# Last stage of a graph network layer: rings of six slots instead of four, aggregate loads from GpSimd's queue

## The chip, the cores and the metric

One core of a Trainium2 chip runs the whole program as one launch. The metric is the device time of that execution in microseconds (us), lower is better. The engines are TensorE (PE), VectorE (DVE), ScalarE (ACT), GpSimd (POOL) and SyncE (SP); DMAs are issued from the instruction queues of SP, ACT and POOL and carried out by 16 DMA engines.

## The reference

x has 100,000 rows of 256 values (float32, 102.4 MB); 25,000 edges (src, dst) with a weight, sorted by dst.

```python
# first layer, h = x
agg = segment_sum(h[src], dst, N)
t   = relu(batchnorm(((1 + eps) * h + agg) @ W1 + b1))
out = relu(batchnorm(t @ W2 + b2 + h))          # u = t @ W2 + b2 + h below
x   = layernorm(x + out)
# second layer
agg2 = segment_sum(edge_weight * (x @ LW.T)[dst], src, N)
x    = layernorm(x + agg2)
```

batchnorm takes mean and variance over all 100,000 rows, layernorm over the 256 values of a row.

## The kernel before

It runs in five stages, each a block in which the five engines follow their own programs and meet through semaphores; between two stages all engines wait for each other. (1) The first layer's aggregation: indirect gathers and accumulating indirect adds. (2) A pass over x and agg in blocks of 512 rows for the statistics of the first batchnorm. (3) The two products, also by 512 rows; it stores u (`ubuf`) and sums up the statistics of the second batchnorm. (4) The message stage: 98 groups of 256 edges; their rows of u and x are gathered, normalized, weighted, multiplied with LW and added to `agg2` by indirect DMAs from POOL's queue. (5) The last stage, which makes the output; the change lies there.

The last stage goes over the rows in 98 blocks (0 to 97) of 1024 rows (the last has 672), 128 partitions with EG = 8 rows each, so that a tile is 1 MB and 8 KB long in a partition. For a block b it loads u, x and agg2 and stores the output, four transfers of 1 MB. Three rings of tiles hold them: `un` (u), `xn` (x, in which x + relu(...) is built), `an` (agg2, in which the result is built and from which it is stored). Each ring has EBUF = 4 slots, slot s = b mod EBUF. `over` (line 50) writes out some steps at either end and makes a hardware loop of EBUF steps of the rest.

What each engine does for a block, in order:

- PE, `step` (L1268): `turn(b, 0)`, `back(b-1, 1)`, `turn(b, 1)`, `back(b, 0)`. `turn` (L1246) waits for the load of u and transposes half of the block (L1253) to PSUM (`ut`); `back` (L1257) waits for ACT's relu and transposes back (L1264) to PSUM (`wr`).
- ACT, `step` (L1317): `relu(b+1, 0)` (batchnorm and relu from `ut` to `wt`, L1288), `store(b-4)` (issues the output's DMA from ACT's queue, L1308), `scaled(b-1)` (first layernorm's scale, 8 operations, L1313), `deviation(b, 0)` (L1296, L1297), `relu(b+1, 1)`, `result(b-3)` (second layernorm, 8 operations, L1302), `deviation(b-2, 1)`. The first four blocks are written out by hand (L1327 to L1336).
- DVE, `step` (L1427): two `add_x` (L1402) for b, statistics of b (L1407), `add_agg(b-2)` (L1419) and statistics of b-2, with the small operations of `inverse` (L1371 to L1389) for blocks b-1 and b-3 in between.
- POOL does nothing.

SP issues all loads from one queue, in order, each behind its wait. `load(b)` (L1233) is: wait until block b-4 is turned (`e_ut`), load u(b); wait until add_agg(b-4) is done (`e_v`, L1237), load x(b) (L1238); then `load_agg(b-2)` (L1228): wait until the store of block b-6 has landed (`e_stored`, L1230), load agg2 of block b-2 (L1231). The loads of u and x for the first EBUF = 4 blocks are issued in the message stage (L943 to L949), one block ahead of every six of its last 24 groups, between SP's loads of `rx` (L940).

Of the kernel before, what the change touches and what calls it, by code (L numbers as in the profile page):

```python
# [16 lines left out]
XPRE = 8  # L17
ERING = 4
EG = 8
EBUF = 4  # L20
KA = 4
AROWS = 4
ASUMS = 24
# [26 lines left out]
def over(eng, lo, hi, unroll, step):  # L50

    first = max(lo, 2 * unroll)
    n = (hi - first) // unroll
    if n < 2:
        first, n = hi, 0
    for b in range(lo, first):
        step(b, b % unroll, b // unroll)  # L60
    if n:
        with eng.Fori(0, n) as i:
            for s in range(unroll):
                b = first + s
                step(i * unroll + b, b % unroll, i + b // unroll)
    for b in range(first + n * unroll, hi):
        step(b, b % unroll, b // unroll)
# [21 lines left out]
def block_of(views, b, P):  # L89
    full, tail = views  # L90
    return full[bass.ds(b, 1)].rearrange("a p d -> (a p) d") if P == 128 else tail


def gnn(nc, x, src, dst, ew, W1, b1, g1, bt1, W2, b2, g2, bt2, eps_gin, LW, out):
    sh = Shapes(x.shape[0], x.shape[1], W1.shape[1], src.shape[0])
    N, D, H, E, C, NG, NB, TP = sh.N, sh.D, sh.H, sh.E, sh.C, sh.NG, sh.NB, sh.TP
    KD, KH, NE, TE, NA = sh.KD, sh.KH, sh.NE, sh.TE, sh.NA
# [7 lines left out]
    xve, agg2ve, uve, outve = (row_blocks(t, sh, EG) for t in (x, agg2, ubuf, out))  # L105
    whole = ExitStack()
    with whole:
# [108 lines left out]
        with ph, nc.Block() as block:  # L216
            @block.sync
            def _(sp):
                sp.wait_ge(idx_cleared, 5)
                load_edges(sp, gsrc, src, idx_loaded)  # L220
                load_edges(sp, key_i[:, 0, :], dst, idx_loaded)
                load_edges(sp, key_i[:, 1, :], src, idx2_loaded)
                load_edges(sp, gdst, dst, idx2_loaded)
                load_edges(sp, wgt, ew, idx2_loaded)
                sp.wait_ge(consts_made, 1)

                def zero(z, slot, use):
                    sp.dma_start(agg_z[bass.ds(z, 1)].rearrange("a p r -> (a p) r"), zrows[:, :]).then_inc(table_zeroed, 16)

                over(sp, 0, sh.NZ, RING, zero)  # L230
                sp.wait_ge(table_zeroed, 16 * sh.NZ)
                for s in range(XPRE):
                    sp.wait_ge(sums_ready, NA - 2 * XPRE + 2 * s)
                    sp.dma_start(xb[s][:, :, :].rearrange("p g d -> p (g d)"), block_of(xv, s, 128)).then_inc(x_loaded[s], 16)
# [656 lines left out]
        un = [sb(f"un{s}", [128, EG, D], f32, next_ph) for s in range(EBUF)]  # L891
        xn = [sb(f"xn{s}", [128, EG, D], f32, next_ph) for s in range(EBUF)]
        un_loaded = [sem(f"un_loaded{s}") for s in range(EBUF)]
        xn_loaded = [sem(f"xn_loaded{s}") for s in range(EBUF)]
# [325 lines left out]
        def sweep(eng, step, lo=0):  # L1220

            over(eng, lo, NE, EBUF, lambda b, s, u: step(b, s, u, 128))
            step(NE, NE % EBUF, NE // EBUF, TE)

        with ph, nc.Block() as block:
            @block.sync
            def _(sp):
                def load_agg(b, s, u, P):  # L1228
                    if not isinstance(b, int) or b >= EBUF:
                        sp.wait_ge(e_stored[s], u * 16)  # L1230
                    sp.dma_start(an[s][0:P].rearrange("p g d -> p (g d)"), block_of(agg2ve, b, P)).then_inc(e_al[s], 16)  # L1231

                def load(b, s, u, P):  # L1233
                    if not isinstance(b, int) or b >= EBUF:
                        sp.wait_ge(e_ut, b * 2 - 2 * EBUF + 2)
                        sp.dma_start(un[s][0:P].rearrange("p g d -> p (g d)"), block_of(uve, b, P)).then_inc(un_loaded[s], 16)
                        sp.wait_ge(e_v, b * 2 - 2 * EBUF + 2)  # L1237
                        sp.dma_start(xn[s][0:P].rearrange("p g d -> p (g d)"), block_of(xve, b, P)).then_inc(xn_loaded[s], 16)  # L1238
                    load_agg(b - 2, (s - 2) % EBUF, u + (s - 2) // EBUF, 128)
                sweep(sp, load, 2)  # L1240
                load_agg(NE - 1, (NE - 1) % EBUF, (NE - 1) // EBUF, 128)
                load_agg(NE, NE % EBUF, NE // EBUF, TE)

            @block.tensor
            def _(pe):
# [33 lines left out]
            @block.scalar  # L1279
            def _(act):  # L1280
                def relu(b, half, P):

                    h2 = b * 2 + half
                    n = 4 * P
                    act.wait_ge(e_ut, h2 + 1)
                    after(act, e_wr, h2 - 1)
                    for h in range(KD):
                        last = nc.scalar.activation(wt[half][:, h, 0:n], ut[half][:, h * 512:h * 512 + n], ACT.Relu,  # L1288
                                                    bias=cols2[:, KD + h:KD + h + 1], scale=cols2[:, h:h + 1])
                    last.then_inc(e_wt, 1)  # L1290

                def deviation(b, j, s, P):

                    act.wait_ge(e_s[j], b + 1)
                    m2 = est[0:P, j, s % 2].rearrange("p q (e c) -> p (q e) c", c=3)[:, :, 2]
                    nc.scalar.activation(esd[0:P, j, s % 2, 1, :], m2, ACT.Identity, bias=epsc[0:P, :], scale=1.0 / D)  # L1296
                    nc.scalar.activation(esd[0:P, j, s % 2, 0, :], m2, ACT.Sqrt, bias=epsc[0:P, :], scale=1.0 / D).then_inc(e_sd[j], 1)  # L1297

                def result(b, s, P):
                    act.wait_ge(e_c[1], b * 5 + 5)  # L1300
                    for g in range(EG):
                        last = nc.scalar.activation(an[s][0:P, g, :], an[s][0:P, g, :], ACT.Identity,  # L1302
                                                    bias=ers[0:P, 1, s % 2, 2, g:g + 1], scale=ers[0:P, 1, s % 2, 0, g:g + 1])
                    last.then_inc(e_out, 1)

                def store(b, s, P):
                    act.wait_ge(e_out, b + 1)
                    act.dma_start(block_of(outve, b, P), an[s][0:P].rearrange("p g d -> p (g d)")).then_inc(e_stored[s], 16)  # L1308

                def scaled(b, s, P):  # L1310
                    act.wait_ge(e_c[0], b * 4 + 4)
                    for g in range(EG):
                        last = nc.scalar.activation(xn[s][0:P, g, :], xn[s][0:P, g, :], ACT.Identity,  # L1313
                                                    scale=ers[0:P, 0, s % 2, 0, g:g + 1])
                    last.then_inc(e_x1, 1)

                def step(b, s, u, P=128, nextP=128):  # L1317
                    relu(b + 1, 0, nextP)
                    store(b - 4, s, 128)
                    scaled(b - 1, (s - 1) % EBUF, 128)  # L1320
                    deviation(b, 0, s, P)
                    relu(b + 1, 1, nextP)
                    result(b - 3, (s - 3) % EBUF, 128)
                    deviation(b - 2, 1, s - 2, 128)
                relu(0, 0, 128)
                relu(0, 1, 128)
                for b in range(4):  # L1327
                    relu(b + 1, 0, 128)
                    if b >= 1:
                        scaled(b - 1, b - 1, 128)  # L1330
                    deviation(b, 0, b, 128)
                    relu(b + 1, 1, 128)
                    if b >= 3:
                        result(b - 3, b - 3, 128)
                    if b >= 2:
                        deviation(b - 2, 1, b - 2, 128)  # L1336
                over(act, 4, NE - 1, EBUF, step)
                step(NE - 1, (NE - 1) % EBUF, None, 128, TE)
                store(NE - 4, (NE - 4) % EBUF, 128)
                scaled(NE - 1, (NE - 1) % EBUF, 128)  # L1340
                deviation(NE, 0, NE, TE)
                result(NE - 3, (NE - 3) % EBUF, 128)
                deviation(NE - 2, 1, NE - 2, 128)
                scaled(NE, NE % EBUF, TE)
                store(NE - 3, (NE - 3) % EBUF, 128)
                result(NE - 2, (NE - 2) % EBUF, 128)
                deviation(NE - 1, 1, NE - 1, 128)
                store(NE - 2, (NE - 2) % EBUF, 128)
                result(NE - 1, (NE - 1) % EBUF, 128)
                deviation(NE, 1, NE, TE)  # L1350
                store(NE - 1, (NE - 1) % EBUF, 128)
                result(NE, NE % EBUF, TE)
                store(NE, NE % EBUF, TE)
                for s in range(EBUF):
                    act.wait_ge(e_stored[s], ((NE - s) // EBUF + 1) * 16)
# [113 lines left out]
```

## Time and profile before

| | |
|---|---|
| median of 3 runs | 5581.14 us (5578.54 to 5587.0) |
| profiled execution, its own time | 5584.56 us |
| profiled execution, span | 5582.5 us |
| PE busy | 4007.3 us (72%) |
| DVE busy | 3815.1 us (68%) |
| ACT busy | 3038.3 us (54%) |
| POOL busy | 2510.0 us (45%) |
| last stage | from 4317 us to the end |

The trace is that of one execution. "Busy" is time in which an engine carried out instructions other than those for registers, branches, semaphores and DMA issues. PE's clock is the share of full speed that was granted. The DMA share is the mean busy share of the 16 DMA engines; a packet counts for as long as it is under way, so the share can pass 1. A wait is put down to the event that came last before it ended.

### The profile page before, as it was taken

How to read it: one execution, taken by the hardware profiler on the slowest of the kernel's cores; microseconds unless marked ns; L12 is line 12 of the kernel's file. 1: busy time of each engine (PE TensorE's matmuls, PEld its weight loads, DVE VectorE, ACT ScalarE, POOL GpSimd, SP SyncE). 2: the span in 40 equal slices, each digit the busy share in tenths (PEclk: the TensorE clock that was granted, in tenths of full speed). 3: DMA queues.
4: the chain of work that ended last, by engine and by line, in shares of the span. 5: the costliest groups of instructions: out<-in, count | busy, mean ns of one | idle time of the engine just before them, and what ended most of it. 6: DMA issues, size and time to landing. Idle time of an engine off the chain costs nothing. (4 is left out here: it accounts for less than half of the span.)

```text
span 5582.5 us, 86828 instructions
## 1 busy us (share of the span) xinstructions
PE 4007.3 (72%) x26830; PEld 2988.0 (54%) x26830; DVE 3815.1 (68%) x6389; ACT 3038.3 (54%) x5247; POOL 2510.0 (45%) x1488
## 2 busy tenths in 40 slices
PE   8133338887999999999999999776665544444453
PEld 6122224444776776776776777565554444444442
DVE  4011119996777777777777777666663887888787
ACT  1000004443666666666666666444442888888888
POOL 7067750000666666666666666588875000000000
PEclk9566669998999999999999999888887667666666
DMA  9955559995555555565555555556665799999997
GB/s 394 425 109 84 90 98 409 410 410 215 198 205 205 214 204 205 214 216 209 213 203 210 207 205 212 180 115 115 116 138 122 281 331 321 330 329 328 328 338 268
DMA packets 342585, 1312.17 MB, mean 235 GB/s; under 512 B 46052, under 2 KB 98020, under 8 KB 267180
## 3 DMA queue, kind: packets, MB, share of 16 engines
q1 hardware_dynamic: 212424, 976.39, 48.8%
q0 software_dynamic: 84672, 128.51, 12.5%
q10 hardware_dynamic: 45428, 206.53, 9.0%
q8 instruction: 29, 0.48, 0.0%
q14 instruction: 32, 0.26, 0.0%
HBM read 821.77 MB, written 489.49 MB: 235 GB/s over the span
## 5 line engine op out<-in xcount | busy, mean ns | idle before, releaser
L792 DVE TENSOR_TENSOR tl<-tf,th 128x512 f16<-128x512 f32 (+1 forms) x784 | 1053.8, 1399 | 267.2 <-ACT th L745 267.2
L863 POOL TENSOR_TENSOR usum<-usum,ub 128x1024 f32<-128x1024 f32 x196 | 643.4, 3283 | 668.9 <-DVE ub L805 668.9
L705 PE MATMUL pc<-w2h,th 128*128 128x256 f16 x3136 | 854.8, 273 | 1.4 <-DVE ub L805 1.4
L706 PE MATMUL pc<-w2l,th 128*128 128x256 f16 x3136 | 854.8, 273 | 0.0
L707 PE MATMUL pc<-w2h,tl 128*128 128x256 f16 x3136 | 854.8, 273 | 0.0
L1253 PE MATMUL ut<-ident,un 128*128 128x128 f32 x1568 | 336.0, 386 | 586.7 <-DMA un<-ubuf 542.6
L757 ACT ACTIVATE sq<-ub 128x1024 f32<-128x1024 f32 x196 | 207.2, 1057 | 778.7 <-DVE ub L805 778.7
L742 ACT ACTIVATE tf<-pt,bias,scale 128x512 f32<-128x512 f32 (+1 forms) x784 | 612.5, 781 | 9.7 <-PE pt L695 9.7
L745 ACT ACTIVATE th<-pt,bias,scale 128x512 f16<-128x512 f32 (+1 forms) x784 | 616.6, 786 | 0.0
L1253 PEld LDWEIGHTS ut<-ident,un 128*128 128x128 f32 x1568 | 287.9, 207 | 610.1 <-issue 438.1
L396 PE MATMUL comb<-rows_x,sel 128*128 128x256 f32 x980 | 275.2, 446 | 451.4 <-DMA rows_x<-in_x,gsrc 294.2
L866 POOL TENSOR_TENSOR qsum<-qsum,sq 128x1024 f32<-128x1024 f32 x196 | 547.9, 2795 | 0.0
L396 PEld LDWEIGHTS comb<-rows_x,sel 128*128 128x128 f32 x980 | 222.2, 230 | 521.6 <-DMA rows_x<-in_x,gsrc 312.4
L695 PE MATMUL pt<-zh,w1h 128*128 128x512 f16 x1568 | 466.7, 379 | 5.4 <-issue 2.9
L547 PE MATMUL pg<-zz 128*128 128x512 f16 (+1 forms) x1568 | 395.9, 352 | 99.7 <-DVE zz L471 99.7
L695 PE MATMUL pt<-zl,w1h 128*128 128x512 f16 x1568 | 467.0, 380 | 0.0
L695 PE MATMUL pt<-zh,w1l 128*128 128x512 f16 x1568 | 466.6, 379 | 0.0
L251 ACT COPY sums<-comb 128x1024 f32<-128x1024 f32 x49 | 49.6, 1012 | 724.2 <-PE comb L396 381.8
L327 DVE TENSOR_TENSOR diag<-ident,kdst 128x512 f32<-128x512 f32 x49 | 33.9, 693 | 575.0 <-PE keyrow L387 575.0
L1313 ACT ACTIVATE xn<-xn,ers 128x256 f32<-128x256 f32 (+1 forms) x784 | 323.6, 495 | 185.2 <-DVE ers L1384 185.1
L1402 DVE TENSOR_TENSOR xn<-wr,xn 128x1024 f32<-128x1024 f32 x196 | 238.3, 1216 | 266.3 <-PE wr L1264 266.2
L286 POOL DMA_INDIRECT agg<-sums,tdst x196 | 309.4, 1578 | 233.3 <-issue 210.5
(180 smaller groups left out, 9489.8 us busy)
## 6 DMA issues: line engine op xcount, KB each, us to landing
agg<-zrows SPq DMA_DIRECT2D x198, 1024.0 KB, 24.7
xb<-in_x SPq DMA_DIRECT2D x195, 512.0 KB, 9.5
ab<-agg SPq DMA_DIRECT2D x195, 512.0 KB, 8.8
xc<-in_x SPq DMA_DIRECT2D x195, 512.0 KB, 4.7
ac<-agg SPq DMA_DIRECT2D x195, 512.0 KB, 5.7
ubuf<-ub ACTq DMA_DIRECT2D x195, 512.0 KB, 4.9
un<-ubuf SPq DMA_DIRECT2D x97, 1024.0 KB, 11.4
xn<-in_x SPq DMA_DIRECT2D x97, 1024.0 KB, 6.4
```

The source lines that it names most:

```text
L396: last = nc.tensor.matmul(comb[g % 2][:, k * D:(k + 1) * D], sel[g % ASEL][j][:, k * 128:(k + 1) * 128], rows_x[g % AROWS][:, j, :], start ...
L547: nc.tensor.matmul(pg[h][:, 0:2 * D - h * 128], w, m, start=False, stop=False, skip_group_check=True)
L695: last = nc.tensor.matmul(pt[m][:, 0:n], w, mv, start=(j == 0), stop=(j == len(terms) - 1))
L705: nc.tensor.matmul(o, th[s][:, k, c], w2h[:, k, :], start=(k == 0), stop=False)
L706: nc.tensor.matmul(o, th[s][:, k, c], w2l[:, k, :], start=False, stop=False)
L707: last = nc.tensor.matmul(o, tl[s][:, k, c], w2h[:, k, :], start=False, stop=(k == KH - 1))
L742: nc.scalar.activation(tf[:, m, 0:n], pt[m][:, 0:n], ACT.Relu, bias=bias1[:, m:m + 1], scale=scale1[:, m:m + 1])
L745: nc.scalar.activation(th[b2][:, m, 0:n], pt[m][:, 0:n], ACT.Relu, bias=bias1[:, m:m + 1], scale=scale1[:, m:m + 1]).then_inc(relu_done, 1)
L792: nc.vector.tensor_tensor(tl[s][:, m, 0:n], tf[:, m, 0:n], th[s][:, m, 0:n], ALU.subtract).then_inc(tl_ready, 1)
L863: nc.gpsimd.tensor_tensor(usum[0:P], usum[0:P], ub[s][0:P], ALU.add).then_inc(usum_done, 1)
L866: nc.gpsimd.tensor_tensor(qsum[0:P], qsum[0:P], sq[0:P], ALU.add).then_inc(u_summed, 1)
L1253: last = nc.tensor.transpose(ut[half][:, h * 512 + g * P:h * 512 + g * P + P], un[s][0:P, half * 4 + g, h * 128:(h + 1) * 128], ident[0:P, ...
```

## The change

EBUF goes from 4 to 6, so that un, xn and an have six slots each, x(b) waits for add_agg(b-6), u(b) for the turning of b-6, and the aggregate load of b for the store of b-6. The message stage loads u and x for six blocks, ahead of every six of its last 36 groups. The aggregate loads go to GpSimd's queue, where each waits for its slot's store alone; SP keeps u and x. ACT's hand-written first blocks become the general step with conditions.

```diff
-EBUF = 4
+EBUF = 6
...
+        def load_agg(eng, b, s, u, P):
+
+            if not isinstance(b, int) or b >= EBUF:
+                eng.wait_ge(e_stored[s], u * 16)
+            eng.dma_start(an[s][0:P].rearrange("p g d -> p (g d)"), block_of(agg2ve, b, P)).then_inc(e_al[s], 16)
+
...
             def _(sp):
-                def load_agg(b, s, u, P):
-                    if not isinstance(b, int) or b >= EBUF:
-                        sp.wait_ge(e_stored[s], u * 16)
-                    sp.dma_start(an[s][0:P].rearrange("p g d -> p (g d)"), block_of(agg2ve, b, P)).then_inc(e_al[s], 16)
-
                 def load(b, s, u, P):
-                    if not isinstance(b, int) or b >= EBUF:
-                        sp.wait_ge(e_ut, b * 2 - 2 * EBUF + 2)
-                        sp.dma_start(un[s][0:P].rearrange("p g d -> p (g d)"), block_of(uve, b, P)).then_inc(un_loaded[s], 16)
-                        sp.wait_ge(e_v, b * 2 - 2 * EBUF + 2)
-                        sp.dma_start(xn[s][0:P].rearrange("p g d -> p (g d)"), block_of(xve, b, P)).then_inc(xn_loaded[s], 16)
-                    load_agg(b - 2, (s - 2) % EBUF, u + (s - 2) // EBUF, 128)
-                sweep(sp, load, 2)
-                load_agg(NE - 1, (NE - 1) % EBUF, (NE - 1) // EBUF, 128)
-                load_agg(NE, NE % EBUF, NE // EBUF, TE)
+                    sp.wait_ge(e_ut, b * 2 - 2 * EBUF + 2)
+                    sp.dma_start(un[s][0:P].rearrange("p g d -> p (g d)"), block_of(uve, b, P)).then_inc(un_loaded[s], 16)
+                    sp.wait_ge(e_v, b * 2 - 2 * EBUF + 2)
+                    sp.dma_start(xn[s][0:P].rearrange("p g d -> p (g d)"), block_of(xve, b, P)).then_inc(xn_loaded[s], 16)
+                sweep(sp, load, EBUF)
+
+            @block.gpsimd
+            def _(pool):
+                sweep(pool, lambda b, s, u, P: load_agg(pool, b, s, u, P))
...
                 def step(b, s, u, P=128, nextP=128):
                     relu(b + 1, 0, nextP)
-                    store(b - 4, s, 128)
-                    scaled(b - 1, (s - 1) % EBUF, 128)
+                    if not isinstance(b, int) or b >= 4:
+                        store(b - 4, (s - 4) % EBUF, 128)
+                    if not isinstance(b, int) or b >= 1:
+                        scaled(b - 1, (s - 1) % EBUF, 128)
                     deviation(b, 0, s, P)
                     relu(b + 1, 1, nextP)
-                    result(b - 3, (s - 3) % EBUF, 128)
-                    deviation(b - 2, 1, s - 2, 128)
+                    if not isinstance(b, int) or b >= 3:
+                        result(b - 3, (s - 3) % EBUF, 128)
+                    if not isinstance(b, int) or b >= 2:
+                        deviation(b - 2, 1, s - 2, 128)
                 relu(0, 0, 128)
                 relu(0, 1, 128)
-                for b in range(4):
...
-                over(act, 4, NE - 1, EBUF, step)
-                step(NE - 1, (NE - 1) % EBUF, None, 128, TE)
+                over(act, 0, NE - 1, EBUF, step)
+                step(NE - 1, (NE - 1) % EBUF, (NE - 1) // EBUF, 128, TE)
```

## Rows read from the trace of the kernel before

**Rows 1.** The page's 40 slices: GB/s of the DMA engines

```profile
GB/s 394 425 109 84 90 98 409 410 410 215 198 205 205 214 204 205 214 216 209 213 203 210 207 205 212 180 115 115 116 138 122 281 331 321 330 329 328 328 338 268
```

**Rows 2.** Stretches: length, busy us and count per engine, PE clock, DMA share, GB/s

```profile
1000.00:1100.00 100.00, 80.84 (x941) 48.40 (x940) 94.57 (x79) 40.77 (x39) 0.00 (x0) 1.00 1.03 410
...
4317.00:4350.00 33.00, 22.49 (x128) 21.55 (x128) 19.18 (x31) 18.20 (x38) 0.00 (x0) 0.71 0.26 99
...
4362.00:4386.00 24.00, 13.53 (x65) 11.70 (x64) 21.65 (x44) 24.00 (x55) 0.00 (x0) 0.57 0.97 370
...
4400.00:5500.00 1100.00, 522.90 (x2778) 485.01 (x2776) 888.34 (x1814) 928.16 (x2068) 0.00 (x0) 0.68 0.93 330
...
5530.00:5583.00 53.00, 7.84 (x40) 6.74 (x40) 31.50 (x73) 37.53 (x88) 0.00 (x0) 0.50 0.49 172
```

**Rows 3.** Waits from 4400 to 5500 us: who, for whom, us, times, longest

```profile
PE ut L1253 <- DMA un<-ubuf: 508.4, 84, 8.4
...
DVE xn L1402 <- PE wr L1264: 211.2, 84, 4.8
ACT xn L1313 <- DVE ers L1384: 165.2, 77, 3.7
```

**Rows 4.** Waits of SP's queue in the same stretch

```profile
SPq L1238 <- DVE an L1419: 707.3, 86, 8.9
SPq L1231 <- DMA out_dram<-an: 248.9, 86, 5.0
```

**Rows 5.** DMA issues in order of time; then the chain that ended last: start, us

```profile
4911.51 0.34 ACTq L1308 DMA_DIRECT2D out_dram<-an  x1
...
4920.96 0.33 SPq L1231 DMA_DIRECT2D an<-agg  x1
...
4921.58 0.33 SPq L1236 DMA_DIRECT2D un<-ubuf  x1
...
4921.58 12.66 DMA un<-ubuf
```

**Rows 6.** Tile xn, its loads in the last stage: ns min/median/max, first and last start

```profile
L1238 SPq DMA_DIRECT2D xn<-in_x x94: 326/333/343, 4348.5 to 5526.5; - x94
```

**Rows 7.** ACT's relu pairs in order of time, at the start of the stage

```profile
4359.77 1.42 ACT L1288 ACTIVATE wt<-ut,cols 128x512 f32<-128x512 f32 x2
...
4381.08 1.43 ACT L1288 ACTIVATE wt<-ut,cols 128x512 f32<-128x512 f32 x2
```

**Rows 8.** DMA issues from 4400 to 5500 us: KB each, median us to landing

```profile
out_dram<-an ACTq DMA_DIRECT2D x87, 1024.0 KB, 9.9
...
an<-agg SPq DMA_DIRECT2D x86, 1024.0 KB, 7.4
un<-ubuf SPq DMA_DIRECT2D x86, 1024.0 KB, 11.6
```

**Rows 9.** Groups of instructions, 4250 us to the end: count, busy, mean ns, idle before

```profile
L1419 DVE TENSOR_TENSOR an<-xn,an 128x1024 f32<-128x1024 f32 x194 | 230.8, 1190 | 0.0
...
L968 POOL DMA_INDIRECT agg<-msums,mtarget x17 | 27.4, 1612 | 26.1 <-DMA agg<-msums,mtarget 13.6 <-DVE mtarget L1032 6.3 <-issue 3.1
```

**Rows 10.** DMA queues (MB, share): 4400 to 5500; 1500 to 2300; 4000 to 4110 us

```profile
q1 hardware_dynamic: 37386, 272.32, 73.7%
q10 hardware_dynamic: 12391, 90.24, 19.4%
...
q0 software_dynamic: 3360, 9.18, 3.6%
...
q0 software_dynamic: 6214, 8.46, 47.0%
```

**Rows 11.** SP's issues in the message stage: start, us from first to last

```profile
4043.19 68.46 SPq L940 DMA_DIRECT2D rx<-xdst  x11
4111.69 0.43 SPq L948 DMA_DIRECT2D un<-ubuf  x1
...
4247.78 0.48 SPq L948 DMA_DIRECT2D un<-ubuf  x1
```

More of the change, by code:

```diff
@@ L1318, in step @@
                     relu(b + 1, 0, nextP)
-                    store(b - 4, s, 128)
-                    scaled(b - 1, (s - 1) % EBUF, 128)
+                    if not isinstance(b, int) or b >= 4:
+                        store(b - 4, (s - 4) % EBUF, 128)
+                    if not isinstance(b, int) or b >= 1:
+                        scaled(b - 1, (s - 1) % EBUF, 128)
                     deviation(b, 0, s, P)
                     relu(b + 1, 1, nextP)
-                    result(b - 3, (s - 3) % EBUF, 128)
-                    deviation(b - 2, 1, s - 2, 128)
+                    if not isinstance(b, int) or b >= 3:
+                        result(b - 3, (s - 3) % EBUF, 128)
+                    if not isinstance(b, int) or b >= 2:
+                        deviation(b - 2, 1, s - 2, 128)
                 relu(0, 0, 128)
                 relu(0, 1, 128)
-                for b in range(4):
[L1328 to L1336, printed above, removed]
-                over(act, 4, NE - 1, EBUF, step)
-                step(NE - 1, (NE - 1) % EBUF, None, 128, TE)
+                over(act, 0, NE - 1, EBUF, step)
+                step(NE - 1, (NE - 1) % EBUF, (NE - 1) // EBUF, 128, TE)
                 store(NE - 4, (NE - 4) % EBUF, 128)
```

## The prediction

> **What bounds the kernel now.** I read the 40 slices of the page first. The last stage is the last quarter of the line: some 330 GB/s, where the long stage of plain loads further left holds 410 [rows 1]. A table of stretches makes this exact. From 4317 to 4350 us the queues are nearly empty (99 GB/s, DMA share 0.26); from 4400 to 5500 DMA share is 0.93 at 330 GB/s, ACT is busy 928 of 1100 us, DVE 888, PE 523, POOL 0 [rows 2]. So nothing is full: DMA is close, ACT next.
>
> Who waits, then: PE 508 us for loads of u, in 84 waits; DVE 211 us for PE's way back; ACT 165 us for DVE's small operations [rows 3]. The second follows from the first: back(b,1) stands behind turn(b+1,0) on PE, and that waits for u. And why is u late? SP's own waits: 707 us until add_agg has freed an x slot, 249 us until a store of the output has landed [rows 4]. One period of the trace shows it [rows 5]: the aggregate load is issued at 4920.96, when the store issued at 4911.51 has landed, and only behind it on SP, at 4921.58, the load of u, which takes 12.66 us. PE wants it before it is there. The load of u needs nothing from that store; it merely stands behind the wait on SP.
>
> The pace: 93 intervals from the x load of block 4 (4348.5) to that of block 97 (5526.5) [rows 6] are 1178 us, **12.67 us a block**. Where u is already there the pace is another: ACT's relu pairs at 4359.77 and 4381.08, two blocks apart, give **10.66 us**, with ACT busy 24.00 of 24 us from 4362 to 4386 [rows 2, 7]. That is the floor of the compute.
>
> **What each part costs.** (a) *Rings of six.* x(b) now waits for add_agg(b-6) instead of b-4, and u(b+1) behind it needs only turn(b-5), long done. In DVE's order, add_agg(b-6) ends in step b-4, and PE wants u(b+1) about step b: four steps or 43 us of lead at 10.66, against the 11.6 us that a load of u takes [rows 8]. Of PE's 508 us nothing is left by this order alone; what is late next is either ACT or the DMA engines themselves. The aggregate load of b waits for store(b-6), issued in ACT step b-2 and landed 9.9 us later [rows 8]; it is used in DVE step b+2, some three steps or 32 us after. Its 7.4 us [rows 8] are covered four times over.
>
> (b) *The bytes.* A tensor is 102.4 MB, so the stage has 409.6 MB. Before, 8.4 MB (four blocks of u and x) are there at the start; 3.3 MB move up to 4350 (99 GB/s x 33 us), 9.1 MB after 5530 (172 GB/s x 53 us) [rows 2], and 388.8 MB in between in 1180 us: 330 GB/s, as the row says. After: 12.6 MB are there; six aggregate blocks wait for nothing, u(6) for turn(0) alone, and they fall into the empty 33 us (7.3 MB); the last 53 us, which are ACT and DVE working off four blocks, stay. **380.6 MB** are left. The rate for them is the unknown. From below, 355 GB/s: today's 330 at 0.93, brought to share 1.0. The plain-load stage shows share 1.03 [rows 2], which gives 366; the 24 us in which ACT was full moved 370 [rows 2]. From above the compute floor ends it: 93 x 10.66 = 991 us. I take 366, as the buffers are now deep enough to keep the engines fed and that row lies between: 380.6 / 0.366 = 1040 us, **140 us less**. By 355 it is 1072 (108 less), by 370 1029 (151 less), by the floor 991 (187 less).
>
> The stage of plain loads holds 410 GB/s over 100 us [rows 2], so HBM alone is not what sets 355 here. The Trainium skill (DMA: Bandwidth & Descriptors, Where 436 GB/s comes from) says that between HBM and SBUF the HBM side binds at about 358 GB/s for a core; by it the middle would take 1063 us, 117 less. The trace does not agree with it as a limit for this lone core.
>
> (c) *Aggregate loads on GpSimd's queue.* SP loses 98 issues of 0.33 us and the wait of 249 us; POOL has nothing else in this stage, so nothing is queued behind its wait, and its issue (1.6 us for an indirect one [rows 9]) is hidden by the 10.66 us between two. The trace has no direct load from this queue. What a byte costs the DMA engines, by bytes over share times time [rows 10]: SP's queue 336 GB/s, ACT's stores 423, POOL's plain gathers 319, POOL's gathers and accumulating adds of the message stage 164. A plain load is nearest to the plain gather, so 102.4 MB cost 321 us of the engines instead of 305: **16 us more**. Nothing less is excluded (rows of 8 KB instead of 1 KB), so from below 0; from above 164 GB/s, 624 us, 319 more.
>
> (d) *Two more blocks in the message stage.* Unloaded, ten groups take 68.0 us, 6.80 each (SP's merged row of eleven loads); with a block of u and x every six groups, 18 groups take 136.1 us, 7.56 each [rows 11]. Twelve more groups get that, 12 x 0.76 = **9 us more**. From below 0, if only the start of the preloading costs; from above 18.
>
> (e) *ACT.* The peeled first blocks become the general step with the same instructions, and the slot of the store is written as (s-4) mod 6: no instruction more. Sum: -140 + 16 + 9 = **-115 us**, from the profiled execution's 5584.6 to about 5470; the median of the runs is 3.4 us lower, which I neglect.
>
> **Rivals.** *Compute sets the pace.* If the rate can go to 393 GB/s (4.19 MB in 10.66 us), ACT becomes full: -187 + 9 = -178, **5406 us**. For it: plain loads hold 410 [rows 2], and queue 1's low 336 [rows 10] may be time that its packets spend waiting for others. Against: 0.93 today leaves 7%, not 19%.
>
> *The engines have no more.* 330 GB/s is what this mix of three loads and a store gives, share or no share. Then only the bytes move: 380.6 / 0.330 = 1153, -27, and +16 +9 leave -2: **5583 us**. Against it stands the 370 of the 24 us; for it, PE's waits would appear in any system whose transfers are the bound.
>
> *GpSimd's queue is dear; this ends slower.* If its loads cost the engines as its message-stage traffic does (164 GB/s), the middle is 1072 + 319 x 0.94 (the first six loads fall into the start) = 1372 us, so +192 + 9: about **5786 us**. It decides from the point where the extra passes the 99 us that the rest gives (108 - 9), a price under 102.4 / (305 + 99) = 253 GB/s. For it: POOL's descriptors are written by software, in all rows of queue 0. Against: that figure comes with accumulation into HBM and 1 KB rows, and the plain gathers beside heavy loads show 319. Related is a block of the issue itself: DVE's add_agg reads two SBUF tiles and runs 2 x 1.19 us a block [rows 9]; in the message stage POOL issues at 1.6 us each beside a busy DVE [rows 9], with no stall of that kind. The Trainium skill (SBUF — State Buffer, SBUF: two separate sides) warns that descriptors from GpSimd can't be written while DVE runs an operation that takes the shared port pair. The trace agrees that it costs little here; even a whole add_agg (2.4 us) would vanish in the 32 us of lead.
>
> **How the numbers follow.** A measurement of this kernel tells about 0.2% (11 us) from no change. Chances: forecast case, the DMA engines full at 355 to 375 GB/s, 0.53; compute or nearly so 0.20; no more rate 0.15, of which 0.07 are faster (where POOL's loads and the preloading cost less than their 25 us), 0.06 the same and 0.02 slower; GpSimd's queue dear 0.12, of which 0.09 are slower, 0.02 the same and 0.01 faster, by where its price lies around 253 GB/s. So faster 0.81, same 0.08, slower 0.11. The range 5405 to 5560 holds the first two cases and the better part of the third; left out are the dear queue, most of no change, and a little below the floor.
>
> **What would show it.** Right: PE's waits for u fall from 508 us to under 100; DMA share 0.97 or more from 4400 on; x loads 11.2 to 11.8 us apart; SP no longer waits on a store; the wait on stores stands on POOL and hurts nobody; the stage starts some 9 us later; DMA is near full in the 33 us at its start. Compute rival: ACT busy over 97%, no wait on a load, period 10.7. No more rate: PE waits for u as before with all queues full, landing times up by half. Dear queue: queue 0's bytes over share times time under 253 GB/s, DVE waiting for an. I am wrong if the middle's GB/s stays under 340.

## The result, and the profile after

The changed kernel takes **5392.1 us** (5389.36 to 5397.85, 4 runs) against 5582.56 us for the kernel before in the same runs: ratio 0.9664, 95% interval 0.9652 to 0.9676, some 190 us less. The profiled execution took 5394.05 us, its span is 5392.4 us, and that of before 5582.5, so the traces show the same 190 us. The forecast was 5470 us with a range from 5405: the sign was right, the size was not, and the measured time lies outside the range, next to the rival in which compute sets the pace (5406 us).

Four stretches of the last stage, with the columns of [rows 2] (PE, its weight loads, DVE, ACT, POOL, PE's clock, DMA share, GB/s):

```profile
4323.00:4356.00 33.00, 21.45 (x134) 20.47 (x133) 21.18 (x33) 19.81 (x41) 3.26 (x6) 0.76 0.62 247
4362.00:4386.00 24.00, 13.00 (x64) 11.56 (x64) 23.32 (x49) 23.91 (x56) 0.53 (x1) 0.64 0.81 307
4400.00:5300.00 900.00, 514.52 (x2713) 459.42 (x2712) 870.28 (x1784) 899.96 (x2037) 44.84 (x85) 0.71 1.00 395
5340.00:5393.00 53.00, 6.95 (x32) 5.60 (x32) 33.57 (x77) 40.38 (x94) 0.00 (x0) 0.50 0.33 125
```

ACT is busy 899.96 of 900 us where it was 928 of 1100 [rows 2], DVE 97%, and the transfers run at 395 GB/s and share 1.00 instead of 330 and 0.93. The start of the stage, nearly empty before, now moves 8.2 MB in 33 us, at share 0.62. The waits from 4400 to 5300 us, all that there are, then those of SP's queue:

```profile
POOL an L1229 <- DMA out_dram<-an: 859.0, 85, 14.3
PEld wr L1265 <- ACT wt L1289: 440.6, 170, 4.0
PE wr L1265 <- ACT wt L1289: 385.5, 170, 3.8
DVE xn L1397 <- PE wr L1265: 27.2, 59, 1.1
```

```profile
SPq L1238 <- DVE an L1414: 797.6, 85, 10.4
```

PE's 508 us for loads of u and ACT's 165 us for DVE [rows 3] are gone; PE now waits for ACT. The wait for a store stands on POOL, 859 us long, and nobody waits for POOL. SP waits for x slots alone; its 249 us for stores [rows 4] are gone. The x loads, from the tile's view:

```profile
L1238 SPq DMA_DIRECT2D xn<-in_x x92: 326/333/342, 4352.5 to 5317.8; - x92
```

91 intervals in 965.3 us are **10.61 us a block** against 12.67. The account between the two spans: the x loads take 1178 - 965.3 = 212.7 us less (187 by the pace, 91 x 2.06, and 25 because there are two intervals fewer, 91 instead of 93); the stretch from the last x load to the end is 74.6 us instead of 56.0 (it is now issued six blocks ahead of its use), 18.6 back; the last stage starts at 4322.5 instead of 4317.0, 5.5 back; its first x load comes 1.5 us sooner after that. 212.7 - 18.6 - 5.5 + 1.5 = 190.1.

What is behind the DMA share, by queue, in the same stretch (packets, MB, share):

```profile
q1 hardware_dynamic: 24360, 177.34, 47.5%
q0 software_dynamic: 12240, 89.13, 28.4%
q10 hardware_dynamic: 12208, 88.96, 23.8%
```

Bytes over share times time: SP's queue 415 GB/s, against 336 before [rows 10]; POOL's 349; ACT's 415. A byte of SP's queue now seems a fifth cheaper, though the queue has lost one of its three loads; e1, with all three on SP, comes to 390. That is where the forecast went wrong, and what the experiments had to clear up.

### The profile page after: what moved, and what is told of

Same layout as the page of the kernel before. It is cut to its first block and busy times, and to the rows that moved or that the text cites. A ratio compares the mean times of both kernels' runs of the same rounds, so it can differ in the third digit from the quotient of the medians.

```text
span 5392.4 us, 86631 instructions
## 1 busy us (share of the span) xinstructions
PE 4017.2 (74%) x26830; PEld 2983.3 (55%) x26830; DVE 3813.5 (71%) x6389; ACT 3023.6 (56%) x5247; POOL 2561.7 (48%) x1586
## 5 line engine op out<-in xcount | busy, mean ns | idle before, releaser
L1265 PE MATMUL wr<-ident,wt 128*128 128x128 f32 x1568 | 317.6, 369 | 437.8 <-ACT wt L1289 437.8
L1265 PEld LDWEIGHTS wr<-ident,wt 128*128 128x128 f32 x1568 | 250.6, 189 | 499.5 <-ACT wt L1289 499.3
L1229 POOL DMA_DIRECT2D an<-agg x98 | 51.8, 529 | 974.5 <-DMA out_dram<-an 965.0
L1303 ACT ACTIVATE an<-an,ers 128x256 f32<-128x256 f32 (+1 forms) x784 | 397.1, 601 | 6.8 <-DVE ers L1384 6.7
```

Of the source, the lines that this page charges most:

```text
L1265: last = nc.tensor.transpose(wr[half][0:P, g * D + h * 128:g * D + (h + 1) * 128], wt[half][:, h, g * P:(g + 1) * P], ident[:, :])
```

## The experiments

Each run is timed beside the kernel before on its own chip; ratios are against that. The lines of code in the views are each kernel's own.

| run | what | us | ratio, 95% |
|---|---|---|---|
| e1 | change, aggregate loads on SP | 5397.0 | 0.9659 (0.9643 to 0.9675) |
| e2 | change, rings of four | 5410.7 | 0.9681 (0.9663 to 0.9698) |
| e3 | change, four blocks preloaded | 5389.5 | 0.9646 (0.9633 to 0.9660) |
| e4 | change, light compute | 5350.6 | 0.9576 (0.9560 to 0.9592) |
| e5 | before, light compute | 5559.1 | 0.9942 (0.9926 to 0.9959) |
| e6 | before, u ahead of the aggregate load | 5394.6 | 0.9651 (0.9635 to 0.9667) |
| e7 | change, stores from SP | 5395.7 | 0.9652 (0.9639 to 0.9666) |
| e8 | change, lightest compute | 5293.4 | 0.9467 (0.9450 to 0.9483) |
| e9 | e8, aggregate loads on SP | 5296.0 | 0.9473 (0.9452 to 0.9493) |
| e10 | change, 1/8 of a scaling on POOL | 5362.7 | 0.9594 (0.9577 to 0.9612) |
| e11 | change, 2/8 on POOL | 5381.8 | 0.9627 (0.9609 to 0.9644) |
| e12 | e6, lightest compute | 5306.7 | 0.9502 (0.9486 to 0.9518) |

### Which part did it: e1, e2, e3

e1: the rings of six alone.

```diff
+                    load_agg(sp, b - 2, (s - 2) % EBUF, u + (s - 2) // EBUF, 128)
-                sweep(sp, load, EBUF)
+                sweep(sp, load, 2)
...
-            @block.gpsimd
```

> The changed kernel with its rings of six, but the aggregate loads issued by SP again, in the old order (x(b), then agg2 of block b-2, then u(b+1)), so that u stands behind the wait for a store as before. Depth theory (mine): the ring's depth alone gives u its lead of four blocks, and it does not matter what SP waits for in between; ACT stays full from 4400 us on, x loads 10.6 us apart, 5385 to 5400 us, the same as the changed kernel within 0.2%. Queue theory: u came late because of the wait in front of it, and freeing SP is what paid; then PE waits for u again, 5450 us or more. Engine theory: the DMA engines carry more when a third queue feeds them; then share over bytes falls back to that of the kernel before (355 GB/s at share 1.0) and the time is 5480 to 5500.

e2: the queue alone.

```diff
-EBUF = 6
+EBUF = 4
```

> The changed kernel with rings of four and four blocks preloaded: the queue move alone. Depth theory: u(b+1) is issued right behind x(b), some 3 us earlier than in the kernel before, and PE still waits for it in most blocks (now 6.0 us in each); x loads 11.4 to 12.2 us apart, 5460 to 5540 us. Queue theory: PE's waits are gone, 5385 to 5410 us. Engine theory: the engines' bytes over share times time rise to 395 GB/s as in the changed kernel.

e3: the preloading of before.

```diff
-                first = max(0, NG - 6 * EBUF)
+                first = max(0, NG - 24)
...
-                for s in range(EBUF):
+                for s in range(4):
...
-                sweep(sp, load, EBUF)
+                sweep(sp, load, 4)
```

> The changed kernel, but the message stage preloads u and x for four blocks as before; those of blocks 4 and 5 are the first loads of the last stage. If the preloading of two more blocks costs the message stage 9 us and buys nothing, because ACT sets the pace from the start, this is 5 to 9 us faster than the changed kernel (5383 to 5387 us). If the two blocks' bytes are needed early, their 4.2 MB at 395 GB/s come back as a wait of 10 us: 5390 to 5400 us.

e1 is as fast as the change, as the depth theory said. But e2 is so too within some 15 us, where that theory expected 5460 or more. So the parts don't add up to the gain: **each alone gives nearly all of it**. In e1 SP still waits 455 us for stores between 4400 and 5300, in front of every u, and PE waits for no load. In e2 PE waits 99 us for u (the profiled execution is the longest of e2's four). The two waits, of e1 and then of e2:

```profile
SPq L1229 <- DMA out_dram<-an: 455.5, 85, 8.4
```

```profile
PE ut L1254 <- DMA un<-ubuf: 99.4, 63, 5.7
```

The engine theory falls with e1, which has the two queues of before: 395 GB/s at share 1.00.

e3 answers a smaller question. Its last indirect add is issued at 4304.4 us, that of the change at 4311.9, that of before at 4306.3: in these profiles the two further blocks cost the message stage 6 to 8 us. e3 is 3 us under the change by the medians and 10 by the ratios, whose intervals overlap: whether leaving it out gains anything is not clear of the noise, but the two blocks' bytes are not missed.

### What the kernel before hung on: e5, e6

e5 and e4 leave out four of the eight operations of `result` (half of the output keeps its values from before the last normalization) and take the second statistics over 128 of 256 columns.

```diff
-                    for g in range(EG):
+                    for g in range(0, EG, 2):
                         last = nc.scalar.activation(an[s][0:P, g, :], ...
...
-                                                  tile[0:P, 2 * q:2 * q + 2, :].rearrange("p g d -> p d g"))
+                                                  tile[0:P, 2 * q:2 * q + 2, 0:D // (1 + j)].rearrange("p g d -> p d g"))
```

> The kernel before with the same work left out as in e4 (four of eight operations of the last normalization, half the columns of the second statistics; all transfers stay). Loop theory (mine now): the kernel before ran round a loop of store landing (9.3 us), aggregate and u loads behind it on SP (12.7 us) and some 16 us of compute, 38 us for three blocks; one result (2.0 us) and one statistics (1.0 us) less in it give 35 us, 11.7 us a block instead of 12.67, 93 x 1.0 = 90 us less, about 5495 us, and GB/s rises to 358. Capacity theory (that of the prediction, where 330 GB/s at share 0.93 leaves 7%): ACT and DVE were not the bound, so the time moves by less than 30 us, 5555 to 5590 us.

3 us a block less of compute, and 0.6% less time, where my loop theory expected some 90 us. The number is the one that the capacity theory named, and by itself e5 doesn't refute that theory; the 395 GB/s of e1 and e6 do. What the loop theory missed is in the chain of waits of e5:

```profile
4943.02 9.56 DMA out_dram<-an
...
4952.59 0.33 SPq L1231
...
4953.48 11.35 DMA un<-ubuf
...
4964.97 1.98 PE ut L1253 x8
...
4967.23 10.55 DMA out_dram<-an
```

A store lands after 9.56 us and releases SP's wait; the aggregate load and behind it the load of u are issued; u lands after 11.35 us; PE turns it; and the next store of the chain goes out 0.3 us later, because on ACT's queue `store(b-4)` stands behind `relu(b+1, 0)`, which waits for that u. From store to store are **24.2 us for two blocks, 12.1 a block, and 20.9 us of it are landings of transfers**. Nothing that e5 leaves out is in it. This is one of the shortest; a more usual one:

```profile
4469.34 11.20 DMA out_dram<-an
...
4481.18 12.33 DMA un<-ubuf
...
4495.91 10.95 DMA out_dram<-an
```

26.6 us, 13.3 a block. Between 4400 and 5500 us 31 of the chain's 38 laps are of this kind (23 to 27.5 us, 25.7 in the mean), and landings are 80% of the chain. (This execution took 5581.0 us; the other three of e5 took 5554.7 to 5562.1 and have no trace.) The kernel before goes round mostly by another lap, that of the loop theory:

```profile
4873.44 9.13 DMA out_dram<-an
4883.20 11.76 DMA un<-ubuf
...
4911.51 9.29 DMA out_dram<-an
```

Here 16.6 us lie between the landing of u(b+1) and the next store of the chain, which by the program's order is `store(b-3)`, behind `result(b-3)`: 38.1 us for three blocks, 12.7 a block. 22 of its 28 laps between 4400 and 5500 take 36 to 41 us; only two are like those of e5, here one with a result's operations between:

```profile
5345.14 9.39 DMA out_dram<-an
...
5355.44 9.95 DMA un<-ubuf
...
5365.52 1.98 PE ut L1253 x8
...
5367.72 3.05 ACT an L1302 x6
...
5370.92 7.68 DMA out_dram<-an
```

So there are two laps of nearly the same length a block. Both pass through a store's landing and the load of u behind it; less compute shortens the long one, and then the short one sets the pace.

So a false dependence held the kernel before: u needs nothing from a store, yet its load stands behind the wait for one in SP's in-order queue; and in the short lap the store in its turn stands behind a relu of that u in ACT's. e6 cuts the first, which both laps share, by the order in which SP issues (the second was left as it is in every run with rings of four):

```diff
                 def load(b, s, u, P):
-                    if not isinstance(b, int) or b >= EBUF:
-                        sp.wait_ge(e_ut, b * 2 - 2 * EBUF + 2)
-                        sp.dma_start(un[s][0:P].rearrange("p g d -> p (g d)"), block_of(uve, b, P)).then_inc(un_loaded[s], 16)
...
+                    sp.wait_ge(e_v, b * 2 - 2 * EBUF + 2)
+                    sp.dma_start(xn[s][0:P].rearrange("p g d -> p (g d)"), block_of(xve, b, P)).then_inc(xn_loaded[s], 16)
+                    if P == 128:
+                        load_u(b + 1, (s + 1) % EBUF, TE if isinstance(b, int) and b == NE - 1 else 128)
                     load_agg(b - 2, (s - 2) % EBUF, u + (s - 2) // EBUF, 128)
...
```

`load_u` is the wait for `e_ut` and the load of u, unchanged.

> The kernel before with one thing changed: SP issues u(b+1) ahead of the aggregate load of block b-2, so that u no longer stands behind the wait for a store. Rings of four, all loads on SP. Loop theory: this cuts the store out of u's path just as the move to GpSimd's queue did in e2, so about the same as e2: 5405 to 5430 us, PE's waits for u under 150 us between 4400 and 5300. If GpSimd's queue itself gave e2 its gain, this stays above 5480.

5394.6 us: rings of four, every load on SP, nothing more preloaded, and the whole gain is there. SP's issues of one period in e6:

```profile
4903.53 0.33 SPq L1235 DMA_DIRECT2D xn<-in_x  x1
4904.14 0.33 SPq L1242 DMA_DIRECT2D un<-ubuf  x1
4908.89 0.33 SPq L1231 DMA_DIRECT2D an<-agg  x1
4914.08 0.33 SPq L1235 DMA_DIRECT2D xn<-in_x  x1
```

u goes out 0.6 us behind x and 4.8 us before the aggregate load; its median landing is 9.1 us (11.6 before [rows 8]), and PE waits 30.8 us for it in 800.

### What the transfers can do: e4, e8, e9, e12

> The changed kernel with less compute in the last stage: four of the eight operations of the last normalization on ACT are left out (2.0 us a block), and the second statistics on DVE take 128 of the 256 columns (1.0 us a block). All transfers stay. Floors: ACT 8.6, DVE 9.2 us a block. If the DMA engines are at their end at 395 GB/s (share 1.00 in the changed kernel) the period stays at 10.6 and the time within 0.3%. If they only followed ACT, their ceiling is that of plain loads, 410 GB/s, and the period falls to 10.2: 91 x 0.4 = 35 us less, about 5355 us. If nothing binds below DVE's floor, 9.3: 5270 us.

e8, e9 and e12 leave out more: six of eight operations of both normalizations on ACT, and all statistics take 64 of 256 columns.

```diff
-                    for g in range(EG):
+                    for g in range(0, EG, 4):
...
+                                                  tile[0:P, 2 * q:2 * q + 2, 0:D // 4].rearrange("p g d -> p d g"))
```

> The changed kernel with most of the last stage's vector work left out: two of eight operations of both normalizations on ACT, 64 of 256 columns in all statistics on DVE; all transfers stay. Floors: ACT 10.6 - 4.4 - 2.9... some 4 us, DVE some 7 us a block, so the transfers set the pace. What the DMA engines can do is read off: 409 GB/s as in e4 if that was their ceiling (period 10.25 us, 5350 us), up to 425 (9.87 us) if e4 was still held by the loop between ACT and DVE: 5310 us.

> e8's kernel (most of the last stage's vector work left out: two of eight operations of both normalizations, 64 of 256 columns in the statistics; all transfers stay) with the aggregate loads on SP instead of GpSimd's queue. Here the DMA engines are the bound, so a dearer queue would show in the time. If a byte costs the same from either queue, as e8's shares say (420 GB/s for each of the three), the time is e8's 5293 us within 0.3%. If GpSimd's queue costs 319 against 336 GB/s as the prediction took, this is 12 to 16 us faster, about 5279 us. If SP's waits now starve the engines, slower.

> e6's kernel (rings of four, all loads on SP, u issued ahead of the aggregate load) with e8's cuts: two of eight operations of both normalizations on ACT, 64 of 256 columns in the statistics; all transfers stay. With rings of six this gave 5293 us and 426 GB/s. If the order alone is what the kernel before lacked and four slots can keep the engines fed, the same within 0.5% (5290 to 5320 us, 415 GB/s or more). If the depth matters once ACT no longer sets the pace, the engines run dry while slots are in use: under 400 GB/s, 5340 us or more, and PE's waits for u grow against e8's 316 us.

The stretch from 4400 to 5200 us in e4, e8, e9 and e12, in this order:

```profile
4400.00:5200.00 800.00, 474.34 (x2499) 423.33 (x2497) 719.29 (x1640) 681.64 (x1564) 41.69 (x79) 0.70 1.00 411
```

```profile
4400.00:5200.00 800.00, 424.25 (x2568) 394.44 (x2569) 562.34 (x1682) 442.75 (x963) 42.30 (x81) 0.76 1.01 426
```

```profile
4400.00:5200.00 800.00, 436.44 (x2595) 414.63 (x2594) 570.12 (x1702) 444.99 (x971) 0.00 (x0) 0.77 1.01 425
```

```profile
4400.00:5200.00 800.00, 434.32 (x2573) 412.74 (x2574) 565.37 (x1682) 443.16 (x965) 0.00 (x0) 0.77 1.01 421
```

Share is 1.00 or 1.01 in all of them and in the change, and the rates are 395, 411, 426, 425, 421 GB/s. **A share of 1.0 is not an end**: the ceiling of this mix of three loads and a store is 426 GB/s or more, 9.8 us a block. e4 at 411 was still held by the compute engines' waits for each other: none of the three waits for a load, and none is full (DVE 719, ACT 682 of 800 us). In e8 PE waits 316 us for u, and the loads of SP's queue pile up, by the median us to landing, in the change and then in e8:

```profile
xn<-in_x SPq DMA_DIRECT2D x85, 1024.0 KB, 7.3
```

```profile
xn<-in_x SPq DMA_DIRECT2D x80, 1024.0 KB, 27.1
un<-ubuf SPq DMA_DIRECT2D x80, 1024.0 KB, 30.7
```

SP issues them as soon as a slot is free, and they take some 20 us longer to land: there the DMA engines are the bound.

e9 prices the queue there: 5296.0 us against e8's 5293.4, the same; by the intervals of the two ratios 16 us more for GpSimd's queue is excluded, some 10 are not. By queue, e8 (packets, MB, share of 800 us):

```profile
q1 hardware_dynamic: 23505, 171.22, 51.0%
q0 software_dynamic: 11675, 84.95, 25.3%
q10 hardware_dynamic: 11572, 84.19, 24.9%
```

420 GB/s from each of the three. In the change POOL's queue came out at 349 and SP's at 415, but with nothing lost by it: away from saturation the figure says how long packets are under way, not what they cost.

e12 against e9 (both with every load on SP): with the order put right, four slots a ring reach 421 GB/s and 5306.7 us, 11 us behind six slots (16 by the ratios). With all work done e6 and e1, four slots and six, are alike: the depth is worth little, and that only if compute is taken away. What ends e12 at 421 is not settled: its x loads land in 7.7 us, so they don't pile up as in e8.

### What is next: e7, e10, e11

```diff
# e7, on SP behind the x load of b
+                    store(b - 7, (s - 7) % EBUF, 128)
# e10 (PG = 1) and e11 (PG = 2), on POOL
+                    for g in range(EG - PG, EG):
+                        last = nc.gpsimd.tensor_scalar(xn[s][0:P, g, :], xn[s][0:P, g, :], ers[0:P, 0, s % 2, 0, g:g + 1], None, ALU.mult)
```

> The changed kernel with the output's stores issued by SP (the store of block b-7 behind the x load of b) instead of ACT. All work done. If ACT sets the pace, the time that the issue takes on its queue (2.6% of the chain between 4400 and 5300 us, 0.28 us a block, with the wait and the address arithmetic some 0.3 to 0.4) comes off: 0.3 x 97 = 25 to 35 us less than the changed kernel, 5357 to 5367 us, until DVE, 96.7% busy, becomes the bound at 10.25 us a block. If the DMA engines already bind at 395 GB/s, nothing: 5385 to 5395 us.

> The changed kernel, all work done, with one of the eight row groups of the first normalization's scaling moved from ACT to GpSimd, which otherwise only issues loads here. ACT has 0.41 us less of its 10.61 us a block, 10.2; DVE, 96.7% busy, then binds at about 10.26. If ACT alone sets the pace: 0.35 x 97 = 34 us less than the changed kernel, 5355 to 5362 us. If the loop between ACT and DVE has no slack, or GpSimd's operation holds DVE up: no gain or slower, 5385 to 5420 us.

> As e10 with two row groups on GpSimd: ACT 9.8 us a block, so DVE (10.26) sets the pace in any case. If e10 is at DVE's floor already, this is within 5 us of e10; if e10 was still held by ACT in part, 5 to 10 us faster; if GpSimd disturbs DVE, slower than e10 by twice e10's harm.

e7 changes nothing (5395.7 us), though ACT sets the pace: its busy time leaves out the issue of DMAs and is 800 of 800 us in the change already, so the 0.34 us of a store's issue lay beside ACT's own operations. Its expectation took a share of the chain for time that can be had. e10 is **the fastest version with all work done, 5362.7 us**, 29 us under the change (39 by the ratios): ACT loses 0.4 us a block, and then ACT (798.5 of 800 us) and DVE (796.1) are both full, at 410 GB/s. e11, with ACT down to 759 of 800 us, is 19 us slower than e10. DVE's adds, in e10 and e11 from 4400 to 5200 (count, busy, mean ns, idle before):

```profile
L1434 DVE TENSOR_TENSOR an<-xn,an 128x1024 f32<-128x1024 f32 x156 | 186.8, 1198 | 0.0
L1416 DVE TENSOR_TENSOR xn<-wr,xn 128x1024 f32<-128x1024 f32 x156 | 185.8, 1191 | 1.3 <-PE wr L1284 1.3
```

```profile
L1434 DVE TENSOR_TENSOR an<-xn,an 128x1024 f32<-128x1024 f32 x154 | 200.8, 1304 | 0.0
L1416 DVE TENSOR_TENSOR xn<-wr,xn 128x1024 f32<-128x1024 f32 x153 | 182.1, 1190 | 0.0
```

The add that reads two SBUF tiles goes from 1198 to 1304 ns, the one that reads PSUM and SBUF stays; POOL's own operation goes from 921 to 1173 ns. One block of e11:

```profile
4903.42 2.33 POOL L1249 TENSOR_SCALAR xn<-xn,ers 128x256 f32<-128x256 f32 x2 [7.57 <-DVE ers L1398]
4903.74 1.23 DVE L1434 TENSOR_TENSOR an<-xn,an 128x1024 f32<-128x1024 f32 x1
...
4905.00 1.38 DVE L1434 TENSOR_TENSOR an<-xn,an 128x1024 f32<-128x1024 f32 x1
```

The Trainium skill (SBUF — State Buffer, SBUF: two separate sides) says that a VectorE operation with two SBUF inputs and a GpSimd operation that reads SBUF exclude each other. The rows agree that the two hold each other up: the second add, 1.17 us in e10, takes 1.38 beside POOL's second operation. A full exclusion they don't show, as the first add takes 1.23 us in e10, with POOL at work during half of it, and 1.21 in the change; but POOL's recorded times are rough. Two such adds a block, 2 x 0.106 x 98 = 21 us, are about all of e11's loss against e10 (19 us).

## Why the prediction was wrong

- *Where the time is lost* (PE waiting for u, u behind SP's wait for a store): right, and e6 shows that u standing behind that wait was all of it. The prediction called u's wait a false one but went on to price the change by bytes, not by the laps.
- *(a), the rings' lead*: right; no wait for u or an is left. That the queue move alone would do it, and the order alone too, it did not say.
- *(b), the rate*: **this is the step that failed.** "Today's 330 at 0.93, brought to share 1.0" gave 355, and the share of 1.03 gave 366. Both take the share of busy DMA engines for a share of what they can do. They did 395 as soon as ACT asked for it and 426 in e8. The middle of the stage was sized at 1040 us by it; the floor of the compute, 991 us, stood in the same paragraph as the other end and is where it went. The 410 of plain loads [rows 2] stood against 366. The bytes were right: 409.6 - 12.6 - 8.2 - 6.6 = 382 MB against 380.6. (The 187 us of that floor is 1178 - 991; from the 1180 that its neighbours use it is 189.) The sum by the figure of the Trainium skill (DMA: Bandwidth & Descriptors, Where 436 GB/s comes from), 358 GB/s, would have missed by more: e8's 426 GB/s are above it, on a lone core.
- *(c), GpSimd's queue*: 16 us dearer was forecast, none is shown (e8 against e9). The rival that hung on it has no ground here: even with a load from POOL every 9.8 us, in e8, the queue cost nothing that can be seen.
- *(d), two more blocks in the message stage*: 9 us forecast, the stage began 5.5 us later.
- *(e), ACT*: right.
- *The rivals*: compute sets the pace had 0.20 and gave 5406 us. Of the 14 us to the measured time, 3.5 are the message stage and 93 x 0.05 = 5 the period of 10.61 for 10.66; the rest is not taken apart. Its counter-argument, "0.93 today leaves 7%, not 19%", is the same mistake as (b). "The engines have no more" is refuted by the change itself (395 GB/s) and by e8.
- *The signs*: those of the waits came (PE no longer waits for u, SP for no store, POOL's wait hurts nobody) and share 1.00. The x loads came 10.61 us apart and not 11.2 to 11.8, and ACT was full: the compute rival's signs. The first 33 us ran at share 0.62 and not near full.
- *The range* ended at 5405, one microsecond beside the rival with 0.20 of the chance; an end so close to a case's centre leaves half of that case out.

Open: why e2 is some 15 us behind e6 (the intervals of the two ratios just overlap), both with four slots and u right behind x. In e2 PE waits 99 us in 900 for u, in e6 31 in 800; that the third queue's loads get in u's way is only a guess.

## What to carry to other kernels

Look for laps that run through in-order queues: here a load stood behind a wait that it did not need, in one lap a store behind an operation that waited for that load, and two landings of transfers held the pace at 12 to 13 us a block under engines that were all partly idle. Taking compute out is half a test of such a lap: the time stays, but it would also stay if the transfers were at their end. The other half is to cut the lap at one place, as e6 does; the cure may be the order of two lines rather than two more buffers. And don't read a DMA share near 1 as a full resource: it says that packets are under way. Take the ceiling from a stretch that is certainly saturated, or leave the compute's floor as the likelier end.

## What the runs showed of the hardware

Three loads and a store of 1 MB each, mixed from two or three queues, reach 421 to 426 GB/s on this lone core (e8, e9, e12), more than the plain loads of 512 KB each (410 [rows 2]). At DMA share 1.00 or 1.01 the same traffic ran at 395, 411 and 426 GB/s, by what compute asked for. A direct load of 1 MB takes GpSimd 0.53 us to issue in the change, and its bytes cost the DMA engines what SP's do, within some 10 us in 5290 (e8, e9). One GpSimd scaling of 128x256 takes 0.92 us against ACT's 0.50 (e10), and two in a row slow DVE's second add of the block by 0.2 us (e11).
